# A Mamba-2 scan in tiles: the decay triangle moves from GpSimd to ScalarE, and VectorE's taps move ahead

## The edit

`rises` leaves GpSimd, where it was one multiplication of 128x1024 after `root`, and becomes eight multiplications of 128x128 at the end of each tile on ScalarE. On VectorE, the first tap of block 2 goes from the front of tile 2 to the end of tile 1, ahead of the mixing; the three taps of block 4 go from behind the mixing of tile 2 and from tile 3 to tile 2 ahead of `times_dt` and of the mixing; and `activate` of block 2 goes from tile 2 to the front of tile 3.

```diff
+            def rises(a, begun=True):                      # ScalarE
+                if a.i == 0:
+                    act.wait_ge(S["a_ready"], a.steps())
+                if begun:
+                    act.wait_ge(S["span_done"], a.slots(-1))
+                act.sem_inc(passed["act"], 1)
+                for h in range(HEADS):
+                    ins = nc.scalar.mul(rise[:, h, :], upto[:, :], a_tok[a.q][:, a.i, h:h + 1])
+                ins.then_inc(S["rise_ready"], 1)
...
                     elif a.i == 1:
                         take_in(ahead, 3, GATE)
+                    rises(a.next(2))
...
-                nc.gpsimd.tensor_tensor(rise[:, :, :], upto[:, :].unsqueeze(1).broadcast_to([P, HEADS, P]),
-                                        a_tok[a.q][:, a.i, :].unsqueeze(2).broadcast_to([P, HEADS, P]), ALU.mult).then_inc(S["rise_ready"], 1)
...
                     root(a)
-                    rises(a.next(2))
...
                     if a.i == 2:
-                        tap(ahead, 2, 0)
                         tap(ahead, 2, 1)
+                    elif a.i == 3:
+                        activate(ahead, 2)
                     decay_inter(a)
...
                     elif a.i == 3:
-                        tap(ahead, 4, 1)
-                        tap(ahead, 4, 2)
                         activate(ahead, 3)
                     finish(a)
...
                     elif a.i == 2:
                         convolve(ahead, 3)
+                        tap(ahead, 4, 0)
+                        tap(ahead, 4, 1)
                     times_dt(to_come)
                     mask(to_come)
-                    if a.i == 2:
-                        activate(ahead, 2)
+                    if a.i == 1:
+                        tap(ahead, 2, 0)
+                    elif a.i == 2:
+                        tap(ahead, 4, 2)
                     weigh(to_come)
-                    if a.i == 2:
-                        tap(ahead, 4, 0)
```

More of the change, by code:

```diff
@@ L561, in _ @@
             decay_factors(first)
+            rises(first, False)
             tanh_z(first, False)
@@ L564, in _ @@
             spans(first)
+            rises(first.next())
             def chunk(c, begun):
@@ L676, in _ @@
             ln_root(2)
-            rises(first, False)
             put_halo(first, False)
@@ L680, in _ @@
             skip(first)
-            rises(first.next())
             pool.wait_ge(S["factors_ready"], 1)
```

## What the kernel has to compute

```python
zxbcdt = jnp.einsum('blc,pc->blp', h, wi)
z, xBC = zxbcdt[..., :D_INNER], zxbcdt[..., D_INNER:D_INNER + CONV_DIM]
dt = jax.nn.softplus(zxbcdt[..., -NHEADS:] + dtb)
xBC = conv_general_dilated(xBC.swapaxes(1, 2), cw, (1,), [(D_CONV - 1, 0)], ..., feature_group_count=CONV_DIM)  # 4 taps
xBC = jax.nn.silu((xBC + cb[None, :, None]).swapaxes(1, 2))
...
dA = jnp.exp(dt * -jnp.exp(a_log))
def step(s, inp):
    dA_t, dt_t, x_t, B_t, C_t = inp
    s = s * dA_t[:, :, None, None] + (dt_t[:, :, None] * x_t)[..., None] * B_t[:, None, None, :]
    return (s, jnp.einsum('bhps,bs->bhp', s, C_t))
...
y = (ys + d_skip[:, None] * xs).reshape(B, L, D_INNER) * jax.nn.silu(z)
y = y * jax.lax.rsqrt(jnp.mean(y * y, axis=-1, keepdims=True) + EPS) * nw
return jnp.einsum('bld,cd->blc', y, wo)
```

## The kernel as it stood

| | |
|---|---|
| time, median of 3 runs | 5137.91 us (5133.47 to 5141.71) |
| the profiled execution: its time, its span | 5137.04 us, 5135.2 us |
| `turn_y` begins in tiles 3, 0, 1, 2 and the next 3 of one step | 1242.14, 1260.16, 1273.47, 1291.98, 1305.94 us |
| ScalarE's copy of 128x128, its mean | 277 ns |
| ScalarE's copy of 128x512, its mean | 586 ns |
| `tanh` of block 1 in tile 2: start, duration | 1296.74 us, 0.62 us |
| ScalarE's `yT` copy in tile 2: start, duration | 1292.67 us, 0.59 us |

### Profiler output for the unedited kernel

The page is one execution under the profiler, slowest core; times in us unless marked ns, Lnnn a source line. Parts: engine busy times, 40 slices in busy tenths (PEclk is TensorE's granted clock), DMA queues, the critical chain, the costliest instruction groups (busy, mean ns, idle before and its releaser), DMA issues. The chain is left out here.

```text
span 5135.2 us, 53686 instructions
## 1 busy us (share of the span) xinstructions
PE 4131.3 (80%) x16379; PEld 2544.0 (50%) x16379; DVE 3150.6 (61%) x4584; ACT 1368.9 (27%) x2562; POOL 1870.4 (36%) x1382
## 2 busy tenths in 40 slices
PE   6999999999999999799978522203888849999999
PEld 3555555555555555466656312201444426666666
DVE  5777777777776767455445699997777722222222
ACT  3444444444444444222212100000000012222222
POOL 2444444444444444100000198824788600000000
PEclk9999999999999999999977655556898869999999
DMA  3000000000000000111100100010001100000000
GB/s 99 5 5 5 5 5 5 5 5 5 6 6 5 5 5 5 30 37 47 37 7 0 66 16 0 0 8 4 7 7 7 6 33 8 12 8 8 8 8 12
DMA packets 91651, 71.20 MB, mean 14 GB/s; under 512 B 34326, under 2 KB 85338, under 8 KB 90970
## 3 DMA queue, kind: packets, MB, share of 16 engines
q1 hardware_dynamic: 80090, 65.10, 4.4%
q0 software_dynamic: 11264, 2.91, 1.0%
HBM read 49.88 MB, written 9.44 MB: 12 GB/s over the span
## 5 line engine op out<-in xcount | busy, mean ns | idle before, releaser
L1968 PE MATMUL se_b<-se_spread,se_is_lane 128*128 128x512 f32 (+1 forms) x1056 | 466.0, 581 | 112.0 <-DVE se_spread L1891 112.0
L2256 DVE SCALAR_TENSOR_TENSOR m_z<-m_by,m_gate_in,m_z 128x256 f32<-128x256 f32 x256 | 123.9, 484 | 672.9 <-PE m_by L2168 672.9
L771 DVE SCALAR_TENSOR_TENSOR x_act<-raw,cw,x_act 128x512 f32<-128x512 f32 x396 | 433.6, 1095 | 51.1 <-ACT x_act L485 44.0
L639 POOL TENSOR_TENSOR x_skip<-x_tok,d_half 128x512 f32<-128x512 f32 x129 | 168.0, 1303 | 797.3 <-ACT x_tok L530 797.3
L2159 PE MATMUL m_bh<-m_tokT,gs_w 128*128 128x512 f32 x1024 | 453.7, 596 | 0.0
L2168 PE MATMUL m_by<-gs_w,m_hid 128*128 128x256 f32 x2048 | 452.5, 379 | 0.0
L2168 PEld LDWEIGHTS m_by<-gs_w,m_hid 128*128 128x128 f32 x2048 | 386.6, 190 | 65.3 <-issue 15.3
L1968 PEld LDWEIGHTS se_b<-se_spread,se_is_lane 128*128 128x128 f32 x1056 | 203.8, 207 | 305.7 <-issue 305.7
L812 DVE TENSOR_TENSOR mix<-span,bank 128x1024 f32<-128x1024 f32 x129 | 157.6, 1222 | 267.7 <-ACT span L539 267.7
L281 PE MATMUL bank<-hT,w_in 128*128 128x512 f32 x660 | 311.8, 603 | 2.0 <-ACT hT L467 1.2
L2224 ACT ACTIVATE m_hid<-m_bh,gs_b 128x512 f32<-128x512 f32 x256 | 175.9, 687 | 509.3 <-PE m_bh L2159 509.3
(11 more groups left out here) (339 smaller groups left out, 7961.5 us busy)
## 6 DMA issues: line engine op xcount, KB each, us to landing
m_w<-in_W SPq DMA_DIRECT2D x32, 512.0 KB, 4.2
bc_act<-bc SPq DMA_DIRECT2D x132, 64.0 KB, 2.1
X<-in_x SPq DMA_DIRECT2D x8, 1024.0 KB, 11.0
out<-X SPq DMA_DIRECT2D x16, 512.0 KB
gs_edge<-in_edges SPq DMA_DIRECT2D x1, 4096.0 KB
te_b_word<-in_edges SPq DMA_DIRECT2D x1, 4096.0 KB, 22.2
gs_w<-in_W SPq DMA_DIRECT2D x8, 512.0 KB
se_src_row<-gs_src_rows,se_src_at POOLq DMA_INDIRECT x176, 2.9
```

The costliest lines, as they stand in the source:

```text
L771: nc.vector.scalar_tensor_tensor(out=block_of(a, o), in0=raw[:, o, :, k:k + P], scalar=cw[:, a.l, m, k:k + 1], in1=block_of(a, o), op0=ALU ...
L1968: mm = nc.tensor.matmul(bank[i][:, 0:w], is_lane[u][:, c, :], row[:, o:o + w], start=False, stop=False, skip_group_check=True)
```

## Measured

Slower: a run takes 1.0% more time than it did.

The changed kernel took 5192.59 us (median of 4 runs, 5186.57 to 5197.98) where the kernel before took 5139.81 us beside it: 1.0104 times as long, 95% interval 1.0087 to 1.0122. It is slower; the forecast was 5045 us.

A forecast was written before the change was run, and what follows sets the result against it. TensorE was taken to set the scan's pace: 5.9 us a step regained less 3.0 for the later turn of y is 2.9, over 32 steps 93 us: 5137.9 - 93 = 5045 us, 8 times in 10 between 4980 and 5125.

The forecast's parts named there:

- That tile 2 would get longer: Tile 2: two added taps, 1.5 us, and block 1's tanh 2 us later, with about 1 us regained.
- the new wait: TensorE's turn of y, waiting for times dt, would begin about 2 to 3.5 us later; say 3.0.
- The products were estimated at 2 us a tile: ScalarE's eight products: 2 us a tile, 0.25 each, ahead of yT copy, logarithm and tanh in tile 2.
- the tanh came 1.98 us later, as forecast: Tile 2: ScalarE's tanh of block 1 would come 2 us later, and VectorE, in order, with it.
- That TensorE's wait at the end of tile 3, ahead of the transposes of x, would nearly vanish and give back 5.9 us a step: Tile 3: TensorE's 3.75 us wait for VectorE nearly vanishes; with 0.8, 0.8 and 0.5 of slowness, 5.9 us a step.
- the slow work behind the old wait: After tile 3's wait, TensorE loses 0.8 us in each half of the span and 0.5 in the transposes.
- the strongest way to the other side: Tile 2's wait as long as the old, TensorE slowed likewise, products over 3 us: 5170 us; slower: 0.13.
- That GpSimd's rise slows VectorE: VectorE's tap beside the rise took 2.34 us against 0.77; the change takes the rise's 1.90 us off GpSimd.

## Looking back

### Why the prediction was wrong

It forecast 93 us less (5045 us); the kernel took 53 us more (5192.59 against 5139.81 us).

**The main cause.** The eight products that ScalarE now does at the end of tile 1 stand, in its program, ahead of the logarithm and tanh of tile 2 that VectorE needs next. With those eight alone issued behind the tanh, and all else as changed, the kernel took 5048.7 us instead of 5192.6: 1.7% faster than before instead of 1.0% slower, a difference of 140 us. VectorE's new order alone took 5093.2 us, and the products alone 5140.1, equal to before. So neither half is slow; it is their meeting in tile 2, where a late tanh and two more taps both push back times dt (VectorE's product of x and dt, which TensorE's transposes of y wait for). TensorE waits 1.94 to 2.82 us for it at the start of tile 3, and in most steps runs at its low clock behind that wait.

**That tile 2 would get longer: right.** The forecast put the new wait at 2 to 3.5 us, say 3.0; tile 2 grew by 2.00 us in layer 0 and 2.89 in layer 1. The products were estimated at 2 us a tile and took 2.44; the tanh came 1.98 us later, as forecast. That the two agree is in part luck: the products begin 0.36 us into the tile, before the yT copy behind them would have begun (0.69 us), and that hides most of what they took beyond the estimate.

On the price of the products, the Trainium skill, "ScalarE: Activation LUTs", section "What ACT_TABLE_LOAD costs", gives an activation 186 ns and 0.833 ns a column, has each pointer operand add about 93 ns, and lets two that follow each other overlap by about as much. By its figures, an estimate, one of 128 columns with one pointer takes 386 ns and each further one 293: eight take 7 x 293 + 386 = 2437 ns. The trace agrees with 2.44 us.

**That TensorE's wait at the end of tile 3, ahead of the transposes of x, would nearly vanish and give back 5.9 us a step: this step failed.** The 5.9 were 3.75 us of wait and 2.1 of slow work behind it. In layer 1 that wait did shrink, from 3.77 to 0.70 us in the mean of its 16 steps; in layer 0 it went only from 3.48 to 2.54. Tile 3 became only 0.94 us shorter in the mean. The other 5.0 us went three ways:

- 0.9 us were never there. The forecast took its figures from one tile 3 of 18.02 us; the mean of 32 is 17.09.
- About 1.6 us were in layer 0, where VectorE's taps do not set the wait ahead of the transposes of x. It ends with the tanh of block 4, behind the scaling of h, behind TensorE's own output projection; after the change it is still 2.55 us there. Even with the products issued later, tile 3 went only from 16.84 to 15.04 us in layer 0, against 17.35 to 12.36 in layer 1: gains of 1.80 and 4.99, of which the mean is 1.6 short of the latter. What that tanh would give if it were issued ahead of the scaling was not tried.
- About 2.45 us went with the new wait (tile 3 is 16.15 us in the mean, and 13.70 with the products issued later), most of it to the low clock behind it. The gate's product (the projection of z) right behind that wait took 3.14 to 3.78 us instead of 1.98 in 27 of 32 steps, and in one of them the granted clock was 0.53 of 2.4 GHz over 6.28 us. With two useless products put into the wait, and times dt as late as in the changed kernel, the gate took 1.98 us in every step, and tile 3 fell by 2.09 us: so 2.09 of the 2.45 us are the clock's and not the late data's.

The forecast counted the slow work behind the old wait as saved, and priced the new wait by its length alone. It named the low clock only as the strongest way to the other side; that way is what came, though with products of 2.44 us and not of over 3. The wait that moved took a slow stretch with it in 27 of 32 steps. Behind its new place stand the gate, the heads' products and the output projection, and in layer 0 the wait that was left begins only behind these: it is 2.5 to 2.6 us whether they ran slow or fast (2.3 in the first two steps), so what they lose is not made up there.

**That GpSimd's rise slows VectorE: right.** In the kernel before, a tap beside the rise took 2.34 us, one alone 0.77; after, the taps' mean fell from 1095 to 881 ns (961 with VectorE's new order alone, 973 with the products alone). The Trainium skill, "GPSIMD Engine Reference", section "Specifications", has GpSimd share its SBUF interfaces with VectorE, in conflict where VectorE reads two SBUF inputs or runs in a 2-port mode. The taps read two, and the trace agrees with 2.34 us beside the rise. The relief is real but was spent: the products issued later turn it into time, for with them tile 3 of layer 1 is 12.36 us, and with the rise left on GpSimd 15.04.

### What to carry to other kernels

When work moves to an idle engine, look at what stands behind it in that engine's program, not at its busy share: ScalarE was 27% busy, and eight small products ahead of one tanh cost 140 us. Price a wait of TensorE as its length plus the slow stretch that may follow it, wherever it ends up, and read a wait's releaser in each kind of step before counting it as saved. Try the halves of a change apart: here one was worth -43 us, the other +4, and both together +53.

### What the runs showed of the hardware

- In the steps shown, waits of TensorE of 1.94 us (layer 0) and 2.82 us (layer 1) were followed by a granted clock of 0.53 (over 6.28 us) and 0.71 (over 3.15 us); one of 0.91 us was not (gate 1.98 us). Equal waits did not always end alike: in the changed kernel the wait of 1.93 to 1.94 us in layer 0 was followed by a gate of 3.31 to 3.78 us in 11 steps and of 1.98 us in five; with the products issued later, two steps of layer 0 had waits of 2.55 and 2.54 us ahead of the transposes of x, and the span's first half behind them took 1.91 us in one and 1.02 in the other, with tiles 3 of 17.03 and 13.85 us.
- A write of 128x256 with a single tensor input, 0.40 us alone, took 1.90 us beside GpSimd's rise, so it is not only instructions with two SBUF tensors that can be held up.
- Two more products, with their waits, in the tile 3 of each step of TensorE's loop came with stalls of 5.1 to 8.4 us, clock loss included, at six of seven seams of the loop; the reason stays open.
